# A graph network's weighted sums: source one-hots made two iterations ahead, and weighted one-hots stored in the order of the comparison

## The chip, the cores and the metric

The kernel runs on one core of a Trainium2 chip. Its engines work side by side, each on its own queue of instructions in order, and are tied to each other by semaphores only: TensorE (PE in the profile, its weight loads PEld), VectorE (DVE), ScalarE (ACT), GpSimd (POOL) and SyncE (SP), which here only issues transfers. The metric is the device time of one execution in microseconds. Before the change it is 8194.36 us, the median of 3 runs (8193.27 to 8195.98).

## The reference

There are 6250 nodes with 128 features each, and 206,250 edges sorted by their destination. The reference normalizes the node rows and runs a graph network of two layers on them. Each layer gives every edge a weight `ew` (a small network on the rows of its two ends, then a sigmoid) and sums rows over the edges into their destination:

```python
deg = jax.ops.segment_sum(ew, col, num_segments=N) + 1.0
dinv = jax.lax.rsqrt(deg)
norm = dinv[row] * ew * dinv[col]
agg = jax.ops.segment_sum(norm[:, None] * xw[row], col, num_segments=N)
agg = agg + (dinv * dinv)[:, None] * xw
```

A third, unweighted layer follows (a mean over neighbours and a product), with the two results added to the input. Only the weighted sum `agg`, computed once in each of the two weighted layers, is touched here.

## The kernel before

An edge stage makes the weights of all edges and stores the gathered source rows to memory in edge order (`kept_d`). After it, `gcn` turns the degrees into `dinv` and calls `sum_kept_round`. One call goes over all edges in 101 iterations (`STEPS`), each of four groups (`U`) of 512 edges, a group being four columns (`SUB`) of 128 edges. There are so 16 columns (`NS`) to an iteration, one edge to a partition in each. On this data the function runs once in each weighted layer: two stages of 101 iterations. I call an iteration's share of the time a turn.

The edges are sorted by destination, so those of a group fall into a window of 32 nodes (`SW`), and the sum over them is a matrix product with a one-hot. In one iteration:

- SyncE loads the source numbers of four groups as bfloat16 rows spread over 64 partitions each (`srcp_row`, four transfers of 64 KB, line 974) and the kept rows (`rows_kept`, four of 256 KB, line 980). Both have two sets of buffers. The source numbers wait for the squares that read the buffer two iterations before, the kept rows for the sums that did. Its loop loads one iteration ahead.
- ScalarE makes the source one-hots `hotp` for each of two pairs of groups (`one_hots`): a squared distance of each source number from the partition's number (line 1001), then a relu of one minus it (line 1005). It also copies the sums out of PSUM (`stage_parts`, line 1011) and the folded windows (`stage_folded`, line 1016).
- TensorE looks `dinv` of the sources up with the one-hots (`look`, line 1045, 24 matmuls to a pair), makes the sums of kept rows weighted by `hotw` (`sums`, line 1058, 16 float32 products, each in two passes with a weight load of its own) and folds the columns' sums into windows (`fold_windows`, line 1067).
- VectorE compares the destinations with the window's 32 places for all 16 columns (`window_hits`, line 1090, stored as place by column), picks each edge's `dinv` from the lookups (line 1099, 16 picks), multiplies it by the edge weight (`wr`, line 1107) and makes the weighted one-hots (`hot_of`, line 1113). These are stored column by place, so the comparison is read across, in steps of 16 bfloat16 elements, and TensorE reads each column's 32 places next to each other.
- GpSimd adds the folded windows to the accumulator (line 1136).

`two_by_two` writes the order out for every engine: a first iteration, a loop of two per pass (with even and odd buffers), and two at the end. In iteration `it`, ScalarE's queue holds the copy of the sums of `it - 1`, the one-hots of `it + 1`, and the copy of the folded windows of `it - 1`. TensorE's holds the lookups of `it + 1`, the sums of `it`, and the fold of `it - 1`. VectorE's holds all its steps of `it`. The lookups' four banks are single: pair by pair, the lookups of `it + 1` wait for the picks of `it`. The one-hots have four slots, two pairs for even and two for odd iterations.

Of the kernel before, what the change touches and what calls it, by code (L numbers as in the profile page):

```python
# [16 lines left out]
def build(nc, x, src, dst, W1, b1, W2, b2, ln1_g, ln1_b, ln2_g, ln2_b, ei_w1, ei_b1, ei_w2, ei_b2,  # L17
          eu_w1, eu_b1, eu_w2, eu_b2, lne_g, lne_b, ew_w, ew_b, L1_W, L1_b, out):

    P = 128  # L20
# [6 lines left out]
    SUB = 4  # L27
    GE = SUB * P
    U = 4
    G = -(-E // (GE * U)) * U  # L30
    STEPS = G // U
# [5 lines left out]
    SW = 32  # L37
# [20 lines left out]
    def done(i):  # L58

        return i + 1 + CREDIT  # L60

    ctx = ExitStack()
    with ctx:
# [48 lines left out]
        pieces = sb("pieces", [P, 3 * NT * D // 2 + 2 * 2 * (P + CELLS + 1) // 2])  # L112
# [6 lines left out]
        o6 = GE  # L119
        win_hit = pieces[:, o6:o6 + U * SUB * SW // 2].bitcast(BF16).rearrange("p (w c) -> p w c", w=SW)  # L120
        o6 += U * SUB * SW // 2
        rel_h = pieces[:, o6:o6 + K // 2].bitcast(F16)
        o6 += K // 2
        hotw = pieces[:, o6:o6 + 2 * U * SUB * SW].rearrange("p (s c w) -> p s c w", s=2, w=SW)
        o6 += 2 * U * SUB * SW
        parts = pieces[:, o6:o6 + 2 * U * D].rearrange("p (s f) -> p s f", s=2)
        o6 += 2 * U * D
# [14 lines left out]
        wr = sb("wr", [P, U * SUB])  # L142
# [800 lines left out]
        def sum_kept_round():  # L943
            looked = [pt[0], pt[1], pu[0], pu[1]]
            parts_bank, fold_bank = pz, pd
            NS = U * SUB
# [3 lines left out]
            def sums_to(i):  # L950

                return SUB * (i + 1) + SUMS

            def looked_to(i):

                return i + 1 + 3 * CREDIT

            def two_by_two(eng, step):

                step(0, 0, 0, True, False)  # L960
                with eng.Fori(0, (STEPS - 3) // 2) as q:
                    step(2 * q + 1, 1, q, False, False)
                    step(2 * q + 2, 0, q + 1, False, False)
                step(STEPS - 2, 1, (STEPS - 3) // 2, False, False)
                step(STEPS - 1, 0, (STEPS - 1) // 2, False, True)

            with nc.Block() as block:
                @block.sync
                def _(sp):
                    def load(it, par):  # L970
                        for q in range(PAIRS):
                            sp.wait_ge(s_sq, done(it * PAIRS + q - 2 * PAIRS))
                            for h in range(2):
                                sp.dma_start(srcp_row[h * HP:(h + 1) * HP, par * PAIRS + q, :],
                                             srcp_d[ds((it * U + 2 * q + h) * GE, GE)].rearrange("(o e) -> o e", o=1)
                                             .broadcast_to([HP, GE])).then_inc(s_win[par * PAIRS + q], 16)
                        for u in range(U):
                            i = it * U + u
                            sp.wait_ge(s_sum, sums_to(i - 2 * U))
                            sp.dma_start(rows_kept[:, par, u, :], kept_d[ds(i, 1), :, :].rearrange("o p f -> (o p) f")  # L980
                                         ).then_inc(s_gat[u][par], 16)

                    def step(it, par, k, first, last):
                        if not last:
                            load(it + 1, 1 - par)
                    load(0, 0)
                    two_by_two(sp, step)

                @block.scalar
                def _(act):  # L990
                    act.preload_act_table(ACT.Relu)
                    for s_ in (s_sq, s_oh, s_stage, s_staged):
                        act.sem_inc(s_, CREDIT)

                    def one_hots(it, par, k):
                        for q in range(PAIRS):
                            n = it * PAIRS + q
                            slot = par * PAIRS + q
                            act.wait_ge(s_win[slot], 32 * (k + 1))
                            act.wait_ge(s_oh, done(n - 1))  # L1000
                            nc.scalar.activation(dist, srcp_row[:, slot, :], ACT.Square,
                                                 bias=neg_p[:, 0:1]).then_inc(s_sq, 1)
                            act.wait_ge(s_sq, done(n))
                            act.wait_ge(s_look, looked_to(2 * (n - 2 * PAIRS) + 1))
                            nc.scalar.activation(hotp[:, slot, :], dist, ACT.Relu,  # L1005
                                                 bias=1.0, scale=-1.0).then_inc(s_oh, 1)

                    def stage_parts(it, par):
                        act.wait_ge(s_sum, sums_to(it * U + U - 1))
                        act.wait_ge(s_fold, done(it - 2))  # L1010
                        nc.scalar.activation(parts[:, par, :], parts_bank[par][:, 0:U * D], ACT.Copy).then_inc(s_stage, 1)

                    def stage_folded(it, par):
                        act.wait_ge(s_fold, done(it))
                        act.wait_ge(s_acc, done((it - 2) * U + U - 1 + U))
                        nc.scalar.activation(folded[:, par, :], fold_bank[par][:, 0:U * SW], ACT.Copy).then_inc(s_staged, 1)

                    def step(it, par, k, first, last):
                        if not first:
                            stage_parts(it - 1, 1 - par)  # L1020
                        if not last:
                            one_hots(it + 1, 1 - par, k + par)
                        if not first:
                            stage_folded(it - 1, 1 - par)
                    one_hots(0, 0, 0)
                    two_by_two(act, step)
                    stage_parts(STEPS - 1, 0)
                    stage_folded(STEPS - 1, 0)

                @block.tensor  # L1030
                def _(pe):
# [20 lines left out]
                    def sums(it, par, k):  # L1052
                        pe.wait_ge(s_hot, done(it))
                        pe.wait_ge(s_stage, done(it - 2))
                        for u in range(U):
                            pe.wait_ge(s_gat[u][par], 16 * (k + 1))
                            for j in range(SUB):
                                nc.tensor.matmul(parts_bank[par][j * SW:(j + 1) * SW, u * D:(u + 1) * D],
                                                 hotw[:, par, u * SUB + j, :],
                                                 rows_kept[:, par, u, j * D:(j + 1) * D],  # L1060
                                                 start=True, stop=True).then_inc(s_sum, 1)

# [5 lines left out]
                                                  fold, start=True, stop=True)  # L1068
                        mm.then_inc(s_fold, 1)

                    def step(it, par, k, first, last):
                        if not last:
                            look(it + 1, 1 - par)
                        sums(it, par, k)
                        if not first:
                            fold_windows(it - 1, 1 - par)
                    look(0, 0)
                    two_by_two(pe, step)
# [3 lines left out]
                def _(dve):  # L1082
# [22 lines left out]
                    def weigh(it):  # L1105
                        dve.wait_ge(s_pick, done(it * U + U - 1))
                        nc.vector.tensor_tensor(wr[:, :], wd[:, :], ew[:, ds(it * NS, NS)], ALU.mult).then_inc(s_w, 1)

                    def hot_of(it, par):
                        dve.wait_ge(s_w, done(it))  # L1110
                        dve.wait_ge(s_hit, done(it))
                        dve.wait_ge(s_sum, sums_to((it - 2) * U + U - 1))
                        nc.vector.tensor_tensor(hotw[:, par, :, :], win_hit.rearrange("p w c -> p c w"),
                                                wr[:, :].unsqueeze(2).broadcast_to([P, NS, SW]),
                                                ALU.mult).then_inc(s_hot, 1)

                    def step(it, par, k, first, last):
                        window_hits(it)
                        for u in range(U):
                            pick(it, u)  # L1120
                        weigh(it)
                        hot_of(it, par)
                    two_by_two(dve, step)

                @block.gpsimd
                def _(pool):
                    pool.sem_inc(s_acc, CREDIT + U)

                    def step(it, par, k, first, last):
                        pool.wait_ge(s_staged, done(it))  # L1130
                        firsts = bases_of(POOL, it)
                        for u in range(U):
                            i = it * U + u
                            a = acc[:, ds(firsts[u], SW)]
                            pool.wait_ge(s_acc, done(i - 1 + U))
                            nc.gpsimd.tensor_tensor(a, a, folded[:, par, u * SW:(u + 1) * SW],  # L1136
                                                    ALU.add).then_inc(s_acc, 1)
                    two_by_two(pool, step)
# [515 lines left out]
```

## Time and profile before

| | |
|---|---|
| time of the profiled execution | 8196.23 us |
| its span | 8194.0 us |
| median of the runs | 8194.36 us |
| first weighted-sum loop, from the first square to the last | 2664.2 to 3514.9 us |
| second one | 5931.7 to 6781.5 us |
| granted TensorE clock, mean over the span | 0.751 |

The span is what the profile covers, from the first to the last instruction; 2.2 us of the execution lie around it. The profile gives the granted clock as a share of 2.4 GHz: 0.50 is 1.2 GHz. Tiles appear under the name of the buffer they are cut from: `pieces` holds the one-hots of VectorE, the sums and the folded windows, `counts` the loaded rows and the source one-hots, `pt` and `pu` the lookups' banks, `pz` those of the sums, `pd` those of the fold. An `[x <- y]` behind an instruction in the timeline is the idle time of its engine before it and what ended it.

### The profile page before, as it was taken

The numbers are of one execution on the slowest core, as the hardware profiler recorded it, in microseconds if no ns is written. First come the engines' busy times: TensorE is split into PE (matmuls) and PEld (weight loads), VectorE is DVE, ScalarE is ACT, GpSimd is POOL, SyncE is SP. The second block draws the span as 40 slices with busy tenths as digits, with TensorE's granted clock in tenths as the row PEclk, the third lists the DMA queues.
The fourth block names the chain that finished last, engine by engine and source line by source line (L and its number), as shares of the span: only waits on it lengthen the run. The fifth ranks groups of instructions, "written<-read, shape, count | busy, mean of one in ns | idle before, by whom it ended". The sixth has DMA issues, their size and how long they took to land. (4 is left out here: it accounts for less than half of the span.)

```text
span 8194.0 us, 197125 instructions
## 1 busy us (share of the span) xinstructions
PE 5411.3 (66%) x47611; PEld 4251.9 (52%) x47611; DVE 4312.0 (53%) x19425; ACT 3052.2 (37%) x5286; POOL 3537.9 (43%) x4859
## 2 busy tenths in 40 slices
PE   0025554554554666647999999999766662899981
PEld 0024444444443555535666666666555552688861
DVE  1134444444444666653555555555566667888852
ACT  0013333333332444423444444444344441566641
POOL 0027777777774111105777777777411110122210
PEclk9955555555555555558999999999855555999985
DMA  0536666666664545516777777777554450000000
GB/s 35 20 103 159 159 160 160 160 161 159 159 161 108 161 154 154 154 56 166 211 210 212 212 209 212 210 212 211 136 155 154 154 154 34 13 0 0 0 16 16
DMA packets 1162591, 1080.98 MB, mean 132 GB/s; under 512 B 383996, under 2 KB 928001, under 8 KB 1161578
## 3 DMA queue, kind: packets, MB, share of 16 engines
q1 hardware_dynamic: 1007392, 656.42, 28.6%
q0 software_dynamic: 155136, 423.83, 20.5%
q8 instruction: 26, 0.43, 0.0%
q14 instruction: 37, 0.30, 0.0%
HBM read 837.53 MB, written 243.87 MB: 132 GB/s over the span
## 5 line engine op out<-in xcount | busy, mean ns | idle before, releaser
L602 POOL DMA_INDIRECT counts<-tab_p,idx x1616 | 1537.0, 951 | 1051.4 <-DMA idx<-src_pad 565.5
L602 POOL DMA_INDIRECT counts<-tab_pr,idx x1616 | 1612.3, 998 | 708.6 <-issue 448.7
L834 PE MATMUL pz<-win,pieces 64*128 64x64 f32 x3232 | 685.4, 382 | 870.7 <-DVE zl L681 714.2
L834 PEld LDWEIGHTS pz<-win,pieces 64*128 64x128 f32 x3232 | 628.5, 288 | 928.0 <-issue 924.6
L1136 POOL TENSOR_TENSOR acc<-acc,pieces 128x32 f32 x808 | 198.4, 246 | 1686.9 <-issue 1583.4
L873 ACT ACTIVATE pieces<-pieces,iota_col 64x512 f32<-64x512 f32 x404 | 288.0, 713 | 1229.5 <-DMA win<-tab_q 1229.5
L820 PE MATMUL pd<-pieces,wts 128*2 128x64 f32 x6464 | 552.7, 263 | 233.2 <-DVE acc L726 214.3
L1216 PE MATMUL pz<-counts,pieces 128*128 128x286 bf16 x4557 | 682.6, 284 | 0.1
L820 PEld LDWEIGHTS pd<-pieces,wts 128*2 128x2 f32 x6464 | 507.3, 104 | 334.3 <-DVE acc L726 312.2
L1099 DVE SCALAR_TENSOR_TENSOR pieces<-iota_t,srct,pt 128x98 f32<-128x98 f32 x1616 | 399.8, 313 | 497.6 <-PE pt L1045 497.5
L666 DVE BATCH_NORM_STATS2 st<-pz 128x6 f32<-128x64 f32 x1616 | 251.8, 218 | 769.6 <-PE pz L806 570.1
L806 PE MATMUL pz<-wv,pieces 128*128 128x65 f32 x3232 | 625.8, 275 | 0.0
L1280 POOL TENSOR_TENSOR acc<-acc,staged_sums 128x11 f32 x806 | 187.8, 233 | 973.6 <-issue 859.6
L904 ACT ACTIVATE pieces<-pu,eub 128x512 f32<-128x512 f32 x404 | 277.6, 687 | 886.5 <-PE pu L795 886.5
L712 DVE TENSOR_SCALAR pieces<-iota_row,rel 128x64 f32<-128x64 f32 x3232 | 605.0, 275 | 0.8
L805 PE MATMUL pz<-wz,pieces 128*128 128x65 f32 x3232 | 604.7, 269 | 0.8 <-ACT pieces L904 0.8
L1045 PE MATMUL pt<-counts 64*128 64x98 bf16 x4848 | 236.8, 279 | 528.0 <-ACT counts L1005 528.0
L1191 DVE TENSOR_SCALAR pieces<-cell_ids,tmpb 128x540 bf16<-128x540 f16 x1612 | 570.8, 354 | 0.0
L681 DVE TENSOR_REDUCE zl<-pieces 128x4 f32<-128x256 f32 x404 | 169.6, 420 | 753.8 <-ACT wts L893 743.3
L1216 PEld LDWEIGHTS pz<-counts,pieces 128*128 128x128 bf16 x4557 | 441.3, 97 | 102.5 <-issue 1.1
L805 PEld LDWEIGHTS pz<-wz,pieces 128*128 128x128 f32 x3232 | 491.0, 192 | 1.6 <-ACT pieces L904 1.6
L806 PEld LDWEIGHTS pz<-wv,pieces 128*128 128x128 f32 x3232 | 491.7, 192 | 0.0
(273 smaller groups left out, 10505.8 us busy)
## 6 DMA issues: line engine op xcount, KB each, us to landing
kept_d<-counts SPq DMA_DIRECT2D x808, 256.0 KB
counts<-kept_d SPq DMA_DIRECT2D x808, 256.0 KB
pieces<-rel_d SPq DMA_DIRECT2D x808, 128.0 KB
counts<-srcp_d SPq DMA_DIRECT2D x808, 64.0 KB
counts<-tab_p,idx POOLq DMA_INDIRECT x1616
counts<-tab_pr,idx POOLq DMA_INDIRECT x1616
win<-tab_qs SPq DMA_DIRECT2D x404, 48.0 KB
idx<-src_pad SPq DMA_DIRECT2D x404, 4.0 KB
```

The lines of the kernel that those rows point to most:

```text
L602: pool.indirect_dma_start(out=rows_gat[:, u, j, 0:width], out_offset=None, in_=table, in_offset=bass.IndirectOffsetOnAxis(ap=idx[:, u // 2 ...
L666: nc.vector.bn_stats(st16[:, u * SUB + j, :], z[:, j, 0:ED])
L712: last = nc.vector.tensor_scalar(hot[:, u, j, :], iota_row[:, :], rel[:, ds(i * SUB + j, 1)], None, ALU.is_equal)
L805: nc.tensor.matmul(o, tT[:, u, j * P:(j + 1) * P], wz[:, :], start=True, stop=False)
L806: last = nc.tensor.matmul(o, uT[:, u % 2, j * P:(j + 1) * P], wv[:, :], start=False, stop=True)
L820: last = nc.tensor.matmul(pd[u % 2][0:2, u // 2 * WIN:(u // 2 + 1) * WIN], wts[:, u, j, :], hot[:, u, j, :], start=(j == 0), stop=(j == SU ...
L834: last = nc.tensor.matmul(pz[u % 2][:, j * ED:(j + 1) * ED], tT[P - WIN:P, u, j * P:(j + 1) * P], win[P - WIN:P, u, 0:ED], start=True, sto ...
L873: nc.scalar.activation(apart, rel_row[:, u, :], ACT.Square, bias=iota_col[P - WIN:P, 0:1], scale=-1.0).then_inc(s_sq, 1)
L904: nc.scalar.activation(uT[:, u % 2, :], pu[u % 2][:, :], ACT.Relu, bias=eub1[:, 0:1]).then_inc(s_urelu, 1)
L1099: last = nc.vector.scalar_tensor_tensor(junk[:, u * SUB + j, :], iota_t[:, :], srct[:, ds(i * SUB + j, 1)], looked[u][:, j * HT:(j + 1) * ...
L1191: last = nc.vector.tensor_scalar(hit_c[:, g % 2, j, :], cell_ids[:, :], code[:, ds(i * 2 + j, 1)], None, ALU.is_equal)
L1216: last = nc.tensor.matmul(pz[par][:, 0:CN], h3[:, k, t, :], counts[:, par, t, :], start=(t == 0 and k == 0), stop=(t == NT - 1 and k == 2))
```

## The change

The tuple that `two_by_two` hands to a step no longer says "first" and "last", but whether there is an iteration before, and how many are left. ScalarE makes the one-hots of iterations 0 and 1 ahead of its loop, and in iteration `it` those of `it + 2` in place of `it + 1`, into the slots of `it`'s parity. The orders of SyncE, TensorE, VectorE and GpSimd stay (their steps take the new arguments). Second, `hotw` is stored as place by column, as the comparison is: `hot_of` reads the comparison straight through and repeats the 16 weights for each place, and TensorE's weight operand takes every 16th float32 element, 32 of them.

```diff
--- before.py
+++ after.py
@@ -121,7 +121,7 @@
-        hotw = pieces[:, o6:o6 + 2 * U * SUB * SW].rearrange("p (s c w) -> p s c w", s=2, w=SW)
+        hotw = pieces[:, o6:o6 + 2 * U * SUB * SW].rearrange("p (s w c) -> p s w c", s=2, w=SW)
...
@@ -957,12 +957,12 @@
             def two_by_two(eng, step):
 
-                step(0, 0, 0, True, False)
+                step(0, 0, 0, 0, STEPS)
                 with eng.Fori(0, (STEPS - 3) // 2) as q:
-                    step(2 * q + 1, 1, q, False, False)
-                    step(2 * q + 2, 0, q + 1, False, False)
-                step(STEPS - 2, 1, (STEPS - 3) // 2, False, False)
-                step(STEPS - 1, 0, (STEPS - 1) // 2, False, True)
+                    step(2 * q + 1, 1, q, 1, STEPS)
+                    step(2 * q + 2, 0, q + 1, 1, STEPS)
+                step(STEPS - 2, 1, (STEPS - 3) // 2, 1, 2)
+                step(STEPS - 1, 0, (STEPS - 1) // 2, 1, 1)
...
@@ -1015,14 +1015,15 @@
-                    def step(it, par, k, first, last):
-                        if not first:
+                    def step(it, par, k, before, left):
+                        if before:
                             stage_parts(it - 1, 1 - par)
-                        if not last:
-                            one_hots(it + 1, 1 - par, k + par)
-                        if not first:
+                        if left > 2:
+                            one_hots(it + 2, par, k + 1)
+                        if before:
                             stage_folded(it - 1, 1 - par)
                     one_hots(0, 0, 0)
+                    one_hots(1, 1, 0)
                     two_by_two(act, step)
...
@@ -1056,7 +1057,7 @@
                                 nc.tensor.matmul(parts_bank[par][j * SW:(j + 1) * SW, u * D:(u + 1) * D],
-                                                 hotw[:, par, u * SUB + j, :],
+                                                 hotw[:, par, :, u * SUB + j],
...
@@ -1110,11 +1111,11 @@
-                        nc.vector.tensor_tensor(hotw[:, par, :, :], win_hit.rearrange("p w c -> p c w"),
-                                                wr[:, :].unsqueeze(2).broadcast_to([P, NS, SW]),
+                        nc.vector.tensor_tensor(hotw[:, par, :, :], win_hit,
+                                                wr[:, :].unsqueeze(1).broadcast_to([P, SW, NS]),
                                                 ALU.mult).then_inc(s_hot, 1)
...
```

## Rows read from the trace of the kernel before

**Rows 1.** One line's instructions, first stage: duration min/median/max in ns, first and last start.

```profile
L1001 ACT ACTIVATE pieces<-counts,neg_p x202: 712/722/730, 2664.2 to 3514.9; 128x512 f32<-128x512 bf16 x101
```

**Rows 2.** Waits, 2700 to 3500: waiter <- awaited: us in total, times, longest.

```profile
ACT pieces L1016 <- PE pd L1067: 440.8, 94, 5.1
...
PE pt L1045 <- ACT counts L1005: 238.0, 94, 2.6
DVE pieces L1099 <- PE pt L1045: 232.6, 94, 2.8
```

**Rows 3.** Timeline of two turns: start us, length us, engine, line, operation, [idle before].

```profile
3000.72 0.28 ACT L1016 ACTIVATE pieces<-pd 128x128 f32<-128x128 f32 x1 [4.24 <-PE pd L1067]
...
3005.90 1.93 PE L1058 MATMUL pz<-counts,pieces 128*32 128x128 f32 x32
...
3007.77 1.92 PE L1067 MATMUL pd<-counts,pieces 128*128 128x32 f32 x8
...
3008.95 1.09 DVE L1113 TENSOR_TENSOR pieces<-pieces,wr 128x512 f32<-128x512 bf16 x1 [0.16 <-DVE wr L1107]
...
3009.81 0.28 ACT L1016 ACTIVATE pieces<-pd 128x128 f32<-128x128 f32 x1 [5.14 <-PE pd L1067]
3010.01 0.60 ACT L1011 ACTIVATE pieces<-pz 128x512 f32<-128x512 f32 x1
3010.21 0.42 DVE L1090 TENSOR_TENSOR pieces<-counts,pieces 128x512 bf16<-128x512 f16 x1 [0.18 <-DVE pieces L1113]
3010.51 0.71 ACT L1001 ACTIVATE pieces<-counts,neg_p 128x512 f32<-128x512 bf16 x1
...
3012.10 1.17 PE L1045 MATMUL pt<-counts 64*128 64x98 bf16 x24 [2.42 <-ACT counts L1005]
...
3013.67 1.17 PE L1045 MATMUL pu<-counts 64*128 64x98 bf16 x24 [0.40 <-ACT counts L1005]
...
3014.77 1.87 PE L1058 MATMUL pz<-counts,pieces 128*32 128x128 f32 x32
...
3016.57 1.08 PE L1067 MATMUL pd<-counts,pieces 128*128 128x32 f32 x8
...
3017.78 0.28 ACT L1016 ACTIVATE pieces<-pd 128x128 f32<-128x128 f32 x1 [4.24 <-PE pd L1067]
```

**Rows 4.** Groups by line, VectorE: busy us, mean ns of one, idle before.

```profile
L1113 DVE TENSOR_TENSOR pieces<-pieces,wr 128x512 f32<-128x512 bf16 x202 | 218.5, 1082 | 34.0 <-DVE wr L1107 33.8
...
L1107 DVE TENSOR_TENSOR wr<-wd,ew 128x16 f32<-128x16 f32 x202 | 35.4, 175 | 27.4
...
L1305 DVE TENSOR_TENSOR h_sb<-h_sb,s 128x6272 f32<-128x6272 f32 x4 | 26.8, 6692 | 0.1
```

**Rows 5.** Windows of 1 us: length, PE busy, granted clock, DMA share, GB/s.

```profile
2999.00:3000.00 1.00, 1.00 (x18) 0.81 0.31 55
...
3001.00:3002.00 1.00, 0.00 (x0) 1.00 0.97 352
3002.00:3003.00 1.00, 0.00 (x0) 0.90 0.91 320
3003.00:3004.00 1.00, 0.77 (x20) 0.50 0.67 202
```

**Rows 6.** One line's weight loads (L1058): duration ns min/median/max.

```profile
L1058 PEld LDWEIGHTS pz<-counts,pieces x6464: 106/177/178, 2674.6 to 6789.0; 128*32 128x32 f32 x196
```

**Rows 7.** Timeline: SyncE's transfer issues of one turn.

```profile
3006.84 2.30 SPq L980 DMA_DIRECT2D counts<-kept_d  x4
...
3009.81 2.56 SPq L974 DMA_DIRECT2D counts<-srcp_d  x4
```

**Rows 8.** Timeline of the loop's start: second group of source numbers, square after it.

```profile
2665.56 2.40 SPq L974 DMA_DIRECT2D counts<-srcp_d  x4
...
2670.63 0.72 ACT L1001 ACTIVATE pieces<-counts,neg_p 128x512 f32<-128x512 bf16 x1 [3.56 <-DMA counts<-srcp_d]
```

**Rows 9.** Window of the first stage: length, busy by engine, clock, DMA share, GB/s.

```profile
2661.00:3530.00 869.00, 566.09 (x8888) 472.86 (x8888) 562.83 (x3536) 346.53 (x607) 98.57 (x402) 0.60 0.49 152
```

More of the change, by code:

```diff
@@ L981, in load @@
                                          ).then_inc(s_gat[u][par], 16)
-                    def step(it, par, k, first, last):
-                        if not last:
+                    def step(it, par, k, before, left):
+                        if left > 1:
                             load(it + 1, 1 - par)
@@ L1016, in stage_folded, with step @@
                         nc.scalar.activation(folded[:, par, :], fold_bank[par][:, 0:U * SW], ACT.Copy).then_inc(s_staged, 1)
-                    def step(it, par, k, first, last):
-                        if not first:
+                    def step(it, par, k, before, left):
+                        if before:
                             stage_parts(it - 1, 1 - par)
-                        if not last:
-                            one_hots(it + 1, 1 - par, k + par)
-                        if not first:
+                        if left > 2:
+                            one_hots(it + 2, par, k + 1)
+                        if before:
                             stage_folded(it - 1, 1 - par)
                     one_hots(0, 0, 0)
+                    one_hots(1, 1, 0)
                     two_by_two(act, step)
@@ L1069, in fold_windows, with step @@
                         mm.then_inc(s_fold, 1)
-                    def step(it, par, k, first, last):
-                        if not last:
+                    def step(it, par, k, before, left):
+                        if left > 1:
                             look(it + 1, 1 - par)
                         sums(it, par, k)
-                        if not first:
+                        if before:
                             fold_windows(it - 1, 1 - par)
@@ L1112, in hot_of, with step @@
                         dve.wait_ge(s_sum, sums_to((it - 2) * U + U - 1))
-                        nc.vector.tensor_tensor(hotw[:, par, :, :], win_hit.rearrange("p w c -> p c w"),
-                                                wr[:, :].unsqueeze(2).broadcast_to([P, NS, SW]),
+                        nc.vector.tensor_tensor(hotw[:, par, :, :], win_hit,
+                                                wr[:, :].unsqueeze(1).broadcast_to([P, SW, NS]),
                                                 ALU.mult).then_inc(s_hot, 1)
-                    def step(it, par, k, first, last):
+                    def step(it, par, k, before, left):
                         window_hits(it)
@@ L1127, in _, with step @@
                     pool.sem_inc(s_acc, CREDIT + U)
-                    def step(it, par, k, first, last):
+                    def step(it, par, k, before, left):
                         pool.wait_ge(s_staged, done(it))
```

## The prediction

> **What bounds the kernel now.** The change touches one function, the weighted-sums loop, which runs twice, so I read its stretch and leave the rest of the span alone. First the length of one turn. The distance squares of the source one-hots come two to an iteration; the first of 202 starts at 2664.2, the last at 3514.9 [rows 1]. Less the 1.57 between the two squares of one iteration, 849.1 us are 100 turns: 8.49 us each. Written out, two turns are 17.06 us (ScalarE's copy of the folded windows at 3000.72 and at 3017.78 [rows 3]), 8.53 each; the first turns are shorter.
>
> Then the waits, in 94 turns [rows 2]: VectorE's picks wait for the dinv lookups on TensorE (232.6 us, 2.47 a turn), TensorE's lookups wait for ScalarE's one-hots (238.0, 2.53), and ScalarE's copy of the folded windows waits for TensorE's fold (440.8, 4.69). Three engines wait in a ring and none is full. The timeline shows the ring [rows 3]: copy of folded windows 3009.81, copy of the sums 3010.01, first square 3010.51, lookups of pair 0 at 3012.10, of pair 1 at 3013.67, sums 3014.77, fold 3016.57, next copy 3017.78. ScalarE holds it for 3.86 us (3009.81 to 3013.67), TensorE for the rest. The queue order closes it: one-hots of iteration i+1 stand on ScalarE behind the copy that needs the fold, the fold stands behind the sums, and the sums behind lookups that need those one-hots. VectorE is only a listener: its weighted one-hots were ready at 3010.04 (3008.95 plus 1.09), long before the sums at 3014.77.
>
> **The change part by part.** *One-hots two ahead.* The same instructions run; per turn ScalarE still does 2 squares, 2 relus and 2 copies. What goes is their place in the ring: the lookups of i+1 now need one-hots made a whole turn earlier and wait only for VectorE to free their banks. So the ring is replaced by the fullest of the engines, and each has to be summed.
>
> VectorE: a turn without its wait is 8.53 - 2.47 = 6.06 us. Lookups of pair 0 may run once the picks of the first two groups are read, beside the picks of the other two, and pair 1 beside the weights, the weighted one-hots and the comparison, about 2 us; so VectorE need not stop.
>
> *Stored order.* The weighted one-hots now read the comparison straight through. Before: 1082 ns for 512 elements [rows 4]. The same operation with nothing strided takes 6692 ns for 6272 elements and 175 ns for 16 [rows 4], 1.042 ns an element, so 175 + 496 x 1.042 = 692 ns. Gain 0.39 us; the bounds are 0 (if the step is not its cost) and 0.39. I take 0.39, as even the row with a broadcast operand shows no more than 1.07 ns an element. That gain counts, as VectorE becomes one of the two fullest: 6.06 - 0.39 = 5.67, and up to 0.18 more for the hand-off ahead of the first pick, which the 2.47 contains (the comparison pays 0.18 behind its own wait [rows 3]): 5.67 to 5.85.
>
> TensorE at the low level: lookups 1.10 a pair (3013.67 to 3014.77), 2.20; sums 1.87 (3005.90 to 3007.77); fold 1.92: 5.99. At the high level the fold shows 1.08 [rows 3]. The granted clock rose from 0.50 (1.2 GHz) to 1.00 (2.4 GHz) at the end of a stretch that was busy throughout, and was at 0.50 again after an idle of some 2.6 us [rows 5]; a TensorE that is nearly always busy should see the high level for much of the time. As much as TensorE saves then, VectorE holds at 5.67 to 5.85.
>
> The price of the stored order lies on TensorE: each of the 32 weight loads of a turn (177 ns for 128x32 [rows 6]) now takes its 32 columns 64 bytes apart. No row shows such a load. Bounds: nothing, since the loads overlap the matmuls of other column groups; and as much as a stepped read costs VectorE, (1082 - 692) / 512 = 0.76 ns an element, times 32 x 32 = 0.78 us a turn. I take nothing to 0.2, nearer the first, as the load's median of 177 ns lies (177 - 106) / 32 = 2.2 ns a column above its shortest, 106 (which I read as the two levels of the clock), so the read is not what paces it at the low one. The row on VectorE shows a stepped read of 1.80 ns an element against 1.04 [rows 4]. The Trainium skill (SBUF — State Buffer, Door 1: The DMA port swizzle) says why: a read that enters a new 16-byte line each time pays a penalty, and four-byte elements are free only inside one line. By that rule the change moves the penalty from VectorE's read to the weight load; the trace agrees for VectorE, and for TensorE it is the first rival below.
>
> *The queues it is moved past.* SyncE still loads one iteration ahead. In its queue the source numbers of i+3 stand behind the kept rows of i+2, which wait for the sums of i. Before, they had a turn to land; now the squares on them want to start right after the copy of the sums of i. Let the sums of i start at 0. The kept rows are issued from 0.94 on (3006.84 against 3005.90) for 2.30, the source numbers 2.97 after those began (3009.81), so at 3.9, in 2.56 for four [rows 7]. At the start of the loop the first square came 5.07 after such a group's first issue (2665.56 to 2670.63, with that wait named [rows 8]); so it starts at 9.0, or earlier, as kept rows lay ahead there too. Both one-hots are then done at 12.0 (3.0 for the two), and pair 0 at 10.4. They are wanted by lookups that start before pick i+3, about 0.6 + 2 x 5.85 = 12.3, so by 11.0. Slack 0.6 us: enough, with little room. New is the wait of the square on these loads; behind it stand the relu, the copy of the folded windows (GpSimd waits) and the next copy of the sums, needed only by a fold more than a turn later. SyncE's own work is 5.53 in this turn (3006.84 to 3012.37 [rows 7]) plus a small step: below 5.85. The transfers are the same bytes in less time: 0.49 of the transfer engines at 8.5 us [rows 9], so about 0.7 at 5.9.
>
> *Two more one-hots before the loop* cost 3 us at each start, beside the loads. I count them inside the unchanged first turns.
>
> **Sum.** VectorE 5.67 to 5.85, TensorE 5.99 or less: I take 5.90 a turn. (8.49 - 5.90) x 100 turns x 2 stages = 518 us. The profiled execution took 8196.2, so 7678; it lies 1.9 above the median of the runs shown, which is nothing beside the bounds. Forecast 7678, alone 7630 to 7710 (5.67 to 6.05).
>
> **Rivals.**
> 1. *The strided weight loads hold TensorE.* With the upper bound TensorE takes 5.99 + 0.78 = 6.77 at the low level: 344 us, 7852. For it: no row shows a load with such a step. Against: a full TensorE has raised its clock [rows 5], and then it falls below VectorE; so more likely halfway, 6.35: 7768. Chance 0.17.
> 2. *SyncE's queue paces the loop.* If issue plus waits come to 6.3 a turn, or the loads land 1.5 us later under 0.7 of the transfer engines (the loop of three turns then is over its slack by 0.9 us, 0.3 a turn: 6.2): 438 to 458 us, 7738 to 7758. For it: 5.53 of 5.9 us is nearly full. Against: nothing waits for SyncE now, and at the start the issues followed each other within 0.05 us. Chance 0.14.
> 3. *The stored order does not quicken VectorE*, so the change does half of what it says: 6.06 to 6.24 a turn, 7710 to 7746. Chance 0.08.
> 4. *Slower than before.* The weight loads lose more than all that the ring gives back: TensorE would have to reach 8.49, 2.50 us above 5.99, 78 ns on each of 32 loads, 2.4 ns on each column. That is three times VectorE's 0.76. From there the time rises by 6.4 us for each ns a load loses: at 100 ns some 8340. Chance 0.04.
> No change to be seen (the ring closes in another place, a wait on the lookups' slots): 0.02.
>
> **How the numbers follow.** Forecast 0.55, the rivals 0.17, 0.14, 0.08, 0.04, no change 0.02. 7610 to 7830 takes in the forecast, with the lower bounds met together (VectorE 5.6: 7618), rival 2, rival 3 and most of rival 1; about 0.15 is outside. A measurement here tells 0.2% (16 us) from no change: faster 0.94, same 0.02, slower 0.04.
>
> **What would show it.** Right: VectorE's wait for lookups falls from 2.47 to under 0.3 us a turn; its weighted one-hots take 0.69; TensorE's wait for one-hots is gone and it waits for VectorE; ScalarE's longest wait is on the source numbers; the mean clock in these stretches rises above 0.60 [rows 9]. Rival 1: the 128x32 loads are longer, the sums take over 2.3 us, and VectorE waits. Rival 2: lookups still wait for one-hots, and these for loads; SyncE has no wait. I am wrong if a turn stays above 6.4 us or falls under 5.6.

## The result and the profile after

The changed kernel takes 7673.68 us (median of 8 runs, 7671.95 to 7682.64) against 8195.38 for the kernel before beside it (8 runs, 8193.27 to 8198.98): a ratio of 0.9364, 95% interval 0.9354 to 0.9375. That is 521.7 us less; 7678 was forecast. The profiled execution took 7681.6 us (span 7679.8).

The distance squares of the two stages, as in [rows 1]; the columns are the shortest, median and longest duration in ns, then the first and last start in us:

```profile
L1001 ACT ACTIVATE pieces<-counts,neg_p x202: 721/722/732, 2670.0 to 3262.4; 128x512 f32<-128x512 bf16 x101
L1001 ACT ACTIVATE pieces<-counts,neg_p x202: 721/722/732, 5676.8 to 6268.9; 128x512 f32<-128x512 bf16 x101
```

Less 1.57 between the two squares of one iteration, 590.8 and 590.5 us are 100 turns: 5.91 us each, where it was 8.49. Over 200 turns that is 516 us; the two profiled executions differ by 514.6. All of the gain is in this loop.

The two stages by engine, as in [rows 9]; the columns are busy time (and count) of TensorE, its weight loads, VectorE, ScalarE and GpSimd, then the granted clock, the share of the transfer engines and GB/s:

```profile
2667.00:3278.00 611.00, 504.60 (x8888) 430.04 (x8888) 520.52 (x3536) 340.76 (x606) 99.36 (x403) 0.68 0.71 217
5675.00:6290.00 615.00, 493.65 (x8896) 420.57 (x8896) 519.85 (x3540) 342.20 (x609) 99.83 (x404) 0.70 0.70 215
```

The granted clock rose from 0.60 to 0.68 and 0.70. The transfer engines' share rose from 0.49 to 0.71, as a turn of 5.9 us asks. No engine is full: TensorE and VectorE are each busy for 80 to 85%. Something still waits. The waits of 540 us in the first stage (some 91 turns), as in [rows 2]; the columns are the sum, the number of waits and the longest:

```profile
POOL acc L1137 <- issue: 404.1, 92, 5.3
ACT pieces L1001 <- DMA counts<-srcp_d: 200.0, 94, 2.9
PEld pu L1046 <- issue: 58.8, 72, 1.3
PE pu L1046 <- ACT counts L1005: 47.2, 67, 1.2
...
PE pt L1046 <- ACT counts L1005: 36.8, 41, 2.3
...
DVE pieces L1100 <- PE pt L1046: 22.8, 40, 1.1
```

The first row is GpSimd's, which has little to do here. VectorE's wait for the lookups fell from 2.47 us a turn to 0.25 (22.8 over 91), and ScalarE's wait for the fold has gone: the ring is broken. But TensorE still waits for one-hots, 84.0 us (47.2 + 36.8), 0.92 a turn, and ScalarE, which makes them, waits 2.2 a turn for source numbers. On SyncE only one wait is seen, that of the kept rows for the sums:

```profile
SPq L980 <- PE pz L1059: 33.4, 60, 1.0
```

The timeline shows how these hang together (start, duration, engine and line; in brackets the idle time before and what ended it):

```profile
3000.75 1.92 PE L1068 MATMUL pd<-counts,pieces 128*128 128x32 f32 x8
...
3002.60 1.17 PE L1046 MATMUL pt<-counts 64*128 64x98 bf16 x24
...
3003.95 0.32 DVE L1100 SCALAR_TENSOR_TENSOR pieces<-iota_t,srct,pt 128x98 f32<-128x98 f32 x1 [1.04 <-PE pt L1046]
...
3004.68 1.95 PE L1059 MATMUL pz<-counts,pieces 128*32 128x128 f32 x32
...
3005.63 2.30 SPq L980 DMA_DIRECT2D counts<-kept_d  x4
3005.68 0.72 ACT L1001 ACTIVATE pieces<-counts,neg_p 128x512 f32<-128x512 bf16 x1 [1.69 <-DMA counts<-srcp_d]
...
3008.60 2.56 SPq L974 DMA_DIRECT2D counts<-srcp_d  x4
...
3012.29 0.72 ACT L1001 ACTIVATE pieces<-counts,neg_p 128x512 f32<-128x512 bf16 x1 [2.90 <-DMA counts<-srcp_d]
...
3013.86 0.73 ACT L1001 ACTIVATE pieces<-counts,neg_p 128x512 f32<-128x512 bf16 x1
...
3013.90 1.08 PE L1046 MATMUL pt<-counts 64*128 64x98 bf16 x24 [2.26 <-ACT counts L1005]
3013.91 0.69 DVE L1114 TENSOR_TENSOR pieces<-pieces,wr 128x512 f32<-128x512 bf16 x1 [0.18 <-DVE wr L1108]
...
3014.72 0.63 ACT L1005 ACTIVATE counts<-pieces 128x512 bf16<-128x512 f32 x1
...
3015.47 1.17 PE L1046 MATMUL pu<-counts 64*128 64x98 bf16 x24 [0.50 <-ACT counts L1005]
...
3016.58 1.51 PE L1059 MATMUL pz<-counts,pieces 128*32 128x128 f32 x32
```

The sums of iteration i start at 3004.68. SyncE then issues the kept rows of i+2 (3005.63) and behind them the source numbers of i+3 (3008.60). Their first pair has landed by 3012.29, where ScalarE's square begins after an idle of 2.90; the second square follows, its relu ends at 3015.35, TensorE looks up the second pair at 3015.47, and only then do the sums of i+2 start, 3016.58. The weighted one-hots for those sums were ready at 3014.60 (3013.91 + 0.69), 1.98 us earlier: the sums stood in TensorE's queue behind lookups of the iteration after, and these behind late source numbers. From sums to sums it is 11.90 us for two turns, 5.95 each.

How late one-hots come to stop VectorE is seen at the top. Its picks at 3003.95 had waited 1.04 us for lookups that began at 3002.60. These did not wait for one-hots themselves: TensorE was busy until then with sums that had stood behind late lookups (late by 0.84 us, at 2997.77), and with a fold of 1.92 us (3000.75) at a granted clock of 0.50. At 1.00 a fold takes 1.08 us (at 3010.56), so the clock has a part in such a stall. Nor does a stall come in every turn: from one weight product (`wr`) to the next, 42 of 100 turns of the first stage and 53 of the second take 5.65 us or less, and the others 6.14 and 6.27 on average.

Two rows on the stored order. The weighted one-hots (count, then busy us, mean ns, and idle time before), and TensorE's loads of them:

```profile
L1114 DVE TENSOR_TENSOR pieces<-pieces,wr 128x512 f32<-128x512 bf16 x202 | 139.8, 692 | 34.0 <-DVE wr L1108 33.8
L1059 PEld LDWEIGHTS pz<-counts,pieces x6464: 132/172/179, 2679.5 to 6275.4; 128*32 128x32 f32 x196
```

692 ns where it was 1082 [rows 4]. The loads' shortest went from 106 to 132 ns, the median from 177 to 172 [rows 6].

### The profile page after: what moved, and what is told of

Same layout as the page of the kernel before. It is cut to its first block and busy times, and to the rows that moved or that the text cites. A ratio compares the mean times of both kernels' runs of the same rounds, so it can differ in the third digit from the quotient of the medians.

```text
span 7679.8 us, 197223 instructions
## 1 busy us (share of the span) xinstructions
PE 5288.7 (69%) x47611; PEld 4168.9 (54%) x47611; DVE 4227.5 (55%) x19425; ACT 3041.0 (40%) x5286; POOL 3545.1 (46%) x4859
## 5 line engine op out<-in xcount | busy, mean ns | idle before, releaser
L834 PE MATMUL pz<-win,pieces 64*128 64x64 f32 x3232 | 701.7, 389 | 857.8 <-DVE zl L681 704.9
L834 PEld LDWEIGHTS pz<-win,pieces 64*128 64x128 f32 x3232 | 644.9, 295 | 915.7 <-issue 913.0
L1190 DVE TENSOR_SCALAR pieces<-part_ids,ew 128x128 bf16<-128x128 bf16 x1612 | 405.2, 251 | 159.3 <-PE pt L1206 82.9
L1001 ACT ACTIVATE pieces<-counts,neg_p 128x512 f32<-128x512 bf16 x404 | 292.2, 723 | 465.8 <-DMA counts<-srcp_d 447.6
```

Source lines behind the costliest of these rows:

```text
L834: last = nc.tensor.matmul(pz[u % 2][:, j * ED:(j + 1) * ED], tT[P - WIN:P, u, j * P:(j + 1) * P], win[P - WIN:P, u, 0:ED], start=True, sto ...
L1190: nc.vector.tensor_scalar(hit_p[:, g % 2, j, :], part_ids[:, :], ew[:, ds(i * 2 + j, 1)], None, ALU.is_equal)
```

## The experiments

The theory after the result: what sets 5.91 is that loop of two turns, from sums to sums through SyncE's queue, and VectorE, whose turn without stalls is shorter, waits. The rivals: VectorE itself sets it (5.67 to 5.85 and some noise), or TensorE with its strided loads does. Each kernel was timed in three rounds against the kernel before; medians are given, with the 95% interval of the ratio to before. A turn is read from each trace's steady part, without the first turns, which are shorter; first and last square, as above, give up to 0.06 less.

**The one-hots ahead, with the old store.** In the changed kernel:

```
-  hotw ... .rearrange("p (s w c) -> p s w c", s=2, w=SW)
+  hotw ... .rearrange("p (s c w) -> p s c w", s=2, w=SW)
-  hotw[:, par, :, u * SUB + j]           # lhs of the sums
+  hotw[:, par, u * SUB + j, :]
   (hot_of as in the kernel before)
```

> One-hots two ahead, weighted one-hots stored as before. Theory: the ring of the three engines is gone by this part alone, and VectorE's floor is the turn of the changed kernel's best turns (5.58 us) plus the 0.39 us that the weighted one-hots take longer (1.08 against 0.69 us): 5.97, with some stalls 6.1 to 6.2 us a turn, so 7715 to 7740 us. Rival (TensorE or the transfers pace the changed kernel, not VectorE): the 0.39 us hides in VectorE's stalls and the time stays within 15 us of 7674 us.

Measured 7700.53 us (0.9383 to 0.9415), 6.00 us a turn. VectorE's turns are even, 5.96 to 6.06 for 90 in 100. It waits for no lookups here; with a product of 1107 ns (1082 in the kernel before; why it is longer is not shown) its turn is the longest, and it paces. The expected extra stalls did not come, as a loop of some 5.9 fits under 5.97. So this part alone is worth 494 of the 521 us.

**The stored order alone**, on the queues of the kernel before:

```
-  one_hots(it + 2, par, k + 1)
+  one_hots(it + 1, 1 - par, k + par)     # and no one_hots(1, 1, 0) ahead
```

> Stored order changed, one-hots one ahead as before. Theory: VectorE only listens to the ring, so its 0.39 us a turn go into a longer wait for the lookups and the time stays at 8195 us within 16 us (0.2%), with the wait at 2.85 us a turn in place of 2.47. Rival (strided weight loads cost TensorE time, which is in the ring): up to 0.78 us a turn more, up to 8350 us.

Measured 8193.67 us (0.9990 to 1.0009), 8.53 a turn. The product takes 692 ns here too, and the 0.39 us that it saves becomes wait (in 59 turns of the first stage):

```profile
ACT pieces L1016 <- PE pd L1067: 272.1, 58, 5.2
DVE pieces L1099 <- PE pt L1045: 168.8, 59, 3.2
```

2.86 us a turn, 2.47 before. In the old ring VectorE was a listener, as the prediction read from [rows 3]. The rival falls with it: the sums on TensorE are a part of this ring, and their strided loads added no time to it.

**The source numbers ahead of the kept rows.** SyncE loads them two iterations ahead and issues them before the kept rows of the next iteration:

```
   def step(it, par, k, before, left):
+      if left > 2:
+          numbers(it + 2, par)
       if left > 1:
           load(it + 1, 1 - par)          # now the kept rows alone
+  numbers(0, 0)
+  numbers(1, 1)
```

> The changed kernel, and SyncE issues the source numbers of two iterations ahead before the kept rows of the next one. Theory: the turns of over 5.6 us in the changed kernel come from one-hots that are late because their source numbers stand behind the kept rows in SyncE's queue (ScalarE waits 2.1 us a turn for them). Then ScalarE's wait for source numbers goes, nearly every turn is VectorE's 5.58 us, and the time falls by some 58 us to about 7616 us. Rival (TensorE at its low clock level is what is late): the wait goes too, but the turn stays at 5.8 to 5.9 us and the time within 15 us of 7674 us.

Measured 7615.47 us (0.9277 to 0.9308): 58 less than the changed kernel, 5.58 a turn, at the same work on every engine. The waits in 81 turns of its first stage:

```profile
POOL acc L1143 <- issue: 322.6, 81, 4.9
ACT pieces L1007 <- DMA counts<-srcp_d: 140.4, 84, 2.9
PEld pu L1052 <- DVE pieces L1106: 53.0, 56, 1.3
...
PE pu L1052 <- DVE pieces L1106: 35.5, 41, 1.2
...
PE pu L1052 <- ACT counts L1011: 10.3, 14, 0.8
PE pt L1052 <- ACT counts L1011: 6.6, 12, 0.7
```

TensorE's wait for one-hots fell from 0.92 to 0.21 us a turn (16.9 over 81); it now waits for VectorE's picks, and VectorE's wait for lookups is no longer in the list. ScalarE still waits for its numbers (1.7 a turn, and I had expected that to vanish), but what it makes is no longer wanted at once. So the order of SyncE's queue set some 0.3 of the 5.91 us. TensorE did not pace: the same matmuls and the same strided loads fit into 5.58. Its granted clock rose with it, to 0.76; but sums of 1.94 us at a granted clock of 0.50 still occur (at 3019.83), and VectorE is not stopped by them.

**The lookups shortened**, to shorten the same loop at another place:

```
-  for k in range(3):
+  for k in range(2):
```

> The changed kernel with the third of the three bfloat16 terms of the lookups left out, 32 of the 48 lookup matmuls of a turn remain, some 0.7 us less of TensorE a turn at the low level. Theory (late source numbers make the stalls): within 15 us of 7674 us, or up to 25 us less, as the lookups themselves are shorter behind late one-hots. Rival (TensorE at its low level): turns near 5.6 us, about 7620 us.

Measured 7646.67 us (0.9315 to 0.9347): 27 less, 5.72 to 5.75 a turn: a little over the theory's 25, and half of the rival's 54. From the second pair's lookups to the sums it is 0.75 us where it was 1.00. Half of this counts per turn, 25 us over 200 turns, so the loop's arithmetic holds roughly; it is no clean verdict, as the clock fell to 0.59 beside it.

**The source numbers in two transfers**, still behind the kept rows, each of 128 KB for both pairs:

```
-  for q in range(PAIRS): ... four dma_start of one pair's half
+  sp.wait_ge(s_sq, done(it * PAIRS + PAIRS - 1 - 2 * PAIRS))
+  for h in range(2): ... dma_start of both pairs' half
```

> The changed kernel with the source numbers of an iteration in two transfers in place of four (both pairs of one half of the partitions together), still behind the kept rows in SyncE's queue. The same bytes; two issues of some 0.6 us less. Theory (the stalls come from source numbers that are issued and landed late): the second pair's numbers are issued 1.2 us earlier, the first pair's are not, as each transfer now carries both; so part of the stalls goes, a turn of 5.65 to 5.8 us, 7625 to 7655 us. Rival (the stalls come from the transfer engines being shared, 0.73 busy, whatever the order of issue): within 10 us of 7674 us.

A miss in sign: 7738.93 us (0.9424 to 0.9456), 65 more than the changed kernel, 6.16 to 6.20 a turn. One group of these transfers, and the square on it:

```profile
3002.02 1.40 SPq L974 DMA_DIRECT2D counts<-srcp_d  x2
...
3007.19 0.72 ACT L1000 ACTIVATE pieces<-counts,neg_p 128x512 f32<-128x512 bf16 x1 [2.78 <-DMA counts<-srcp_d]
```

The square starts 5.17 us after the first issue, in the rows of the changed kernel 3.69 (3008.60 to 3012.29). The 5.17 is one of the longest; on average over 78 turns of the first stage it is 4.56 against 3.82, and from the sums to that square 8.10 against 7.57. SyncE is done sooner, but the first pair must now wait for the bytes of both pairs. That this is the whole reason is argued, not shown. What is shown: one-hots later than before, a longer turn, so the loop answers in both directions.

**Both at once: numbers first, in two transfers.**

```
+  numbers(it + 2, par)                   # ahead of the kept rows
+  for h in range(2): ... dma_start of both pairs' half
```

> The kernel with the source numbers first, and these in two transfers an iteration in place of four. There VectorE shows no wait, but SyncE shows none either. Theory (VectorE paces it, 5.58 us a turn without a wait): the time stays within 12 us of 7615 us, and SyncE shows a wait for the sums. Rival (SyncE's eight issues are 5.57 us and pace it, VectorE being just as long by chance): with six issues the turn falls to 5.4 us or less, below 7580 us.

Measured 7618.94 us (0.9279 to 0.9310), 5.58 a turn. Off the loop, the later landing costs nothing. It also settles a doubt on the run with the numbers first: its SyncE showed no wait, and its eight issues filled the turn. Here they are six, and SyncE waits 1.3 us a turn (81 turns), with the turn unchanged:

```profile
SPq L981 <- PE pz L1064: 105.4, 81, 1.8
```

VectorE has two waits left in these turns, both for its own instruction before:

```profile
DVE pieces L1096 <- DVE pieces L1119: 14.4, 81, 0.2
DVE pieces L1119 <- DVE wr L1113: 14.0, 81, 0.2
```

So VectorE's own work, 5.58 us, is the floor.

**Numbers first, with the old store.**

```
+  numbers(it + 2, par)                   # ahead of the kept rows
   (hotw stored column by place, as in the kernel before)
```

> The kernel with the source numbers first, and the weighted one-hots stored as before. Theory (the stored order is worth its whole 0.39 us of VectorE once nothing but VectorE paces the loop, and strided weight loads cost nothing): a turn of 5.97 to 6.0 us, 7690 to 7700 us, no faster than the one-hots two ahead alone (7700 us), since there VectorE was already the pace. Rival (source numbers first gain by themselves, whatever VectorE needs): some 58 us below 7700, near 7640 us.

Measured 7701.15 us (0.9379 to 0.9410), 5.99 to 6.00 a turn. With it the four corners are complete:

| | old store | new store |
|---|---|---|
| numbers behind the kept rows | 7700.5 | 7673.7 |
| numbers first | 7701.2 | 7615.5 |

The stored order is worth 27 us in this change and 86 once the loop is out of its way (0.41 us a turn x 200 = 82; by the ratios to the kernel before, which took 8199.27 beside the last run and 8194.23 beside the one with the numbers first, it is 84). The late numbers cost nothing at a VectorE turn of 6.00 and 58 us at 5.58.

**The weighted one-hots on GpSimd** (numbers first), to take 0.69 us from VectorE:

```
-  nc.vector.tensor_tensor(hotw[:, par, :, :], win_hit, ...)      # in VectorE's step
+  nc.gpsimd.tensor_tensor(hotw[:, par, :, :], win_hit[:, par, :, :], ...)
   (win_hit twice; GpSimd's adds one iteration later;
    VectorE's wr waits for GpSimd's product of the iteration before)
```

> The kernel with the source numbers first, and the weighted one-hots made on GpSimd in place of VectorE (two buffers for the comparison, the accumulator's adds one iteration later in GpSimd's queue). VectorE's floor falls from 5.58 by 0.69 + 0.18 us to 4.71. Theory: VectorE paces the kernel with the numbers first, so the turn falls until the next engine is full: SyncE with 4.98 to 5.53 us of issues a turn or TensorE (5.99 at the low clock level, less at the high one), 5.2 to 5.4 us, 7540 to 7580 us. Rival (GpSimd needs over 1.5 us for the 512 products, and with its adds, 1.7 us and the reading of four bases, it is the full one): a turn of 5.6 us or more, no better than 7615 us.

A miss: 7614.78 us (0.9272 to 0.9303), 5.55 a turn. That is the rival's time, but not by its cause: the product takes GpSimd 1.21 us, not over 1.5. Two rows, of 90 turns, and SyncE's issues:

```profile
L1132 POOL TENSOR_TENSOR pieces<-pieces,wr 128x512 f32<-128x512 bf16 x90 | 108.5, 1205 | 133.3 <-DVE wr L1115 133.3
L1097 DVE TENSOR_TENSOR pieces<-counts,pieces 128x512 bf16<-128x512 f16 x90 | 73.1, 812 | 20.7 <-issue 20.5
```

```profile
3005.31 2.56 SPq L974 DMA_DIRECT2D counts<-srcp_d  x4
3008.19 2.18 SPq L982 DMA_DIRECT2D counts<-kept_d  x4
3010.65 2.53 SPq L974 DMA_DIRECT2D counts<-srcp_d  x4
3013.47 2.31 SPq L982 DMA_DIRECT2D counts<-kept_d  x4
3016.45 1.90 SPq L974 DMA_DIRECT2D counts<-srcp_d  x3
```

Two limits stand right behind VectorE. SyncE's eight issues and small steps take 5.57 us a turn (3005.31 to 3016.45 is two turns), without a wait. And VectorE's comparison, 426 ns in the changed kernel, takes 812 here on average.

**The same, with the numbers in two transfers**, so that SyncE has room:

```
-  for q in range(PAIRS): ... four dma_start of one pair's half
+  for h in range(2): ... dma_start of both pairs' half
   (on the kernel with the product on GpSimd)
```

> The same with the source numbers in two transfers an iteration, which takes two issues from SyncE. If SyncE is the full one there, the turn falls again by up to 0.4 us, to 7480 to 7540 us; if TensorE or GpSimd is, it stays within 15 us of the kernel with four.

Measured 7570.34 us (0.9221 to 0.9252), 5.32 to 5.36 a turn: better, but short of what was expected. The comparison shows why. In two turns one behind the other:

```profile
3000.45 1.17 POOL L1131 TENSOR_TENSOR pieces<-pieces,wr 128x512 f32<-128x512 bf16 x1 [1.45 <-DVE wr L1114]
3000.69 1.20 DVE L1096 TENSOR_TENSOR pieces<-counts,pieces 128x512 bf16<-128x512 f16 x1 [0.45 <-issue]
...
3006.01 0.43 DVE L1096 TENSOR_TENSOR pieces<-counts,pieces 128x512 bf16<-128x512 f16 x1
...
3006.21 1.24 POOL L1131 TENSOR_TENSOR pieces<-pieces,wr 128x512 f32<-128x512 bf16 x1 [2.69 <-DVE wr L1114]
```

Started after GpSimd's product, the comparison lasts 1.20 us and ends 0.27 after the product does; started before it, 0.43. The product is then only 0.08 longer (1.24 against 1.16 in the run below, where no comparison is beside it). The Trainium skill (SBUF — State Buffer, Who interferes with whom) says that a VectorE instruction with two SBUF inputs contends with a GpSimd instruction that reads SBUF, and that the order of issue decides which of them is blocked. These rows agree, at 0.77 us a collision.

**The comparison moved off the collision**, between the picks of the second and the third group:

```
   for u in range(U):
       pick(it, u)
+      if u == 1 and left > 1:
+          window_hits(it + 1, 1 - par)
```

> The kernel with the weighted one-hots on GpSimd and two transfers of source numbers, and the comparison of the next iteration between the picks of the second and the third group in place of behind the weights. Theory (in that kernel every other turn is 5.77 us in place of 4.54 because the comparison runs beside GpSimd's products and takes 1.2 us in place of 0.43): the comparison takes 0.43 us everywhere, and the turn falls from 5.35 to 4.6 to 5.1 us, 7420 to 7520 us. Rival (TensorE at its low level, or the transfer engines at 0.8 and more, pace it): the comparison is short, but the time stays within 20 us of 7570 us.

Measured 7540.25 us (0.9184 to 0.9215), the fastest of all: 133 us under the changed kernel, 655 under the one before, but neither the theory's 7520 or less nor the rival's 7550 or more. The collision is gone (mean 432 ns):

```profile
L1096 DVE TENSOR_TENSOR pieces<-counts,pieces 128x512 bf16<-128x512 f16 x95 | 41.0, 432 | 0.0
```

The turn, 5.2 us on average, is still longer than I expected, and uneven (4.69 and 5.08, now and then 6.68). The waits in 87 turns now lie on several engines:

```profile
POOL pieces L1133 <- DVE wr L1114: 159.7, 87, 2.7
ACT pieces L1021 <- PE pd L1073: 104.7, 85, 3.6
...
PE pz L1064 <- POOL pieces L1133: 70.4, 69, 1.9
...
DVE pieces L1105 <- PE pt L1051: 37.8, 25, 2.1
```

A ring again, this time through GpSimd's product: GpSimd waits for VectorE's weights, TensorE's sums for GpSimd, VectorE's picks now and then for TensorE. Which link paces it stays open.

## Why the prediction was right, and where it was not

*The ring and what replaces it.* Right: the fold's ring was replaced, VectorE's wait for the lookups went to 0.25 us (under 0.3 was named), and all of the gain lies in the 200 turns. Right too that VectorE was a listener before, as the run of the stored order alone shows. Not right is that the fullest engine alone replaces the ring.

*The stored order on VectorE.* 692 ns worked out from two other groups of the same operation, 692 measured, and 0.41 a turn gained where VectorE is full (6.00 against 5.58 to 5.59).

*VectorE's floor.* 5.67 to 5.85 was taken; the floor is 5.58. The sum 8.53 - 2.47 - 0.39 is 0.09 too long, so a little more than the named wait goes with the stall; without one the first pick starts even before the comparison's end (3015.15 against 3015.20 in the changed kernel).

*TensorE.* 5.99 at the low level was the upper end. It did not pace, and the granted clock rose to 0.68 to 0.70, and to 0.76 at 5.58 a turn.

*The strided loads.* Nothing to 0.2 was taken. The shortest load rose by 26 ns for 32 columns, 0.81 ns a column, close to VectorE's 0.76 an element that I gave as the upper bound. The median did not rise, and nothing is lost on the path: not in the old ring, of which the sums are a part, and not here, where TensorE has room (rival 1 has fallen). The sign that I named for rival 1, longer loads, was thus half there without its effect.

*SyncE's queue: the step that failed.* I gave it a slack of 0.6 us in a loop of three turns, with a pair 0 that VectorE's picks of i+3 want. The demand that counts comes from TensorE's queue: both pairs of i+3 are looked up ahead of the sums of i+2, so the loop has two turns. In the average of 87 turns it is 7.56 us from the sums to the square (9.0 was taken; the landing, put at 5.07 in it, came to 3.82), 3.24 to the lookups of the second pair and 1.00 to the sums of two iterations on: 11.80. VectorE's floor over two turns is 11.16, so a turn is 0.32 us over the floor. These parts are two turns by definition, so their sum names the links but does not show that they pace. That is shown by the run with the numbers first, where one link is taken out and the turn is the floor. And the 0.32 is an average: about half of the turns run at the floor.

So the forecast of 5.90 was met by another sum: a floor 0.09 lower than my range, and a wait that I had put down as slack. That these two come to 5.90 again, and the time to within 5 us of the forecast, is luck. The mechanism is rival 2's, with its sign (lookups wait for one-hots, these for loads); its prices, 6.2 and 6.3, were too high, and SyncE is not quite without a wait. Of my own signs, "TensorE's wait for one-hots is gone" missed with 0.92 us a turn; "ScalarE's longest wait is on the source numbers" was seen, but I had read it as harmless. The runs with the numbers first show that it cost 58 us.

## What to carry to other kernels

When work is made earlier on one engine, follow the inputs back to the queue that issues their loads: what stands there behind a wait for an old consumer closes a new loop, and its length is counted in turns by the order of every queue on the way. A late input delays not only its reader but all that stands behind the reader in the same queue; here that was the sums, which free the buffers for the next loads. A gain on an engine that waits is worth nothing alone (0 us here), part of itself beside another limit (27), and all of it once that limit is gone (86): measure such parts in all four corners.

## What the runs showed of the hardware

- TensorE's float32 loads of 32 columns that lie 64 bytes apart show a price in the shortest loads, 132 ns against 106, and none in the median: 172 against 177, and 173 with the stored order alone, where the granted clock of the stage is 0.60 as before. The Trainium skill (SBUF — State Buffer, Door 1: The DMA port swizzle) states a penalty for each access that enters a new 16-byte line; VectorE's 1082 against 692 ns and the shortest loads agree, the median does not show it. The new product also repeats the weights in another order, so the step's own share of the 390 ns is not separated.
- A GpSimd product of 512 elements takes 1.16 to 1.21 us on average where VectorE needs 0.69, and holds up a VectorE comparison with two SBUF inputs that is started after it: 1.20 us in place of 0.43. Started first, the comparison keeps its 0.43, and the product takes 1.24.
- Two transfers of 128 KB in place of four of 64 KB free SyncE of 1.2 us (1.40 against 2.56), but the first reader started 4.56 us after the first issue on average, not 3.82.
